# Half of the inverse norms by a reciprocal, a root on ScalarE and one Newton round, and PSUM copies for the recurrence's first group

## The chip, the cores and the metric

The kernel runs as one program on all 8 cores of one Trainium2 chip. Each core takes 4 of the 32 batch items, and the cores exchange nothing. The metric is the device time of the slowest core in microseconds (us). Of the engines, PE (TensorE) multiplies matrices into PSUM, DVE (VectorE) and POOL (GpSimd) work elementwise, ACT (ScalarE) copies and evaluates functions, and SP issues most DMAs.

## The reference

An image of 96x96 becomes 36 patch tokens of 256 features; 32 text tokens are put behind them. A gated delta rule runs over these 68 tokens in 16 heads of 16 dimensions, and then a mixture of 8 experts (2 chosen) with a shared expert follows.

```python
q, k = l2norm(qkv[0]), l2norm(qkv[1]); v = qkv[2]
alpha, beta = sigmoid(x @ Wg.T + bg), sigmoid(x @ Wb.T + bb)
def step(S, (q, k, v, a, b)):                      # S: 16 x 16 for each head
    Sk = S @ k
    S = a * (S - b * outer(Sk, k)) + b * outer(v, k)
    return S, S @ q
h = h + scan(step, 0, layernorm(h)) @ Wout.T
h = h + moe(layernorm(h))
```

## The kernel before

The tokens are two tiles, i = 0 (36 image tokens for each batch item, 144 in all) and i = 1 (32 text tokens, 128 in all). The recurrence is the part that runs one step after another. It works on 128 lanes (4 batch items, 16 heads, 2 halves of 8 rows) and takes 4 tokens at a time as a chunk, 9 chunks of the image and then 8 of the text, numbered g = 0 to 16 in `chunk`. For every chunk DVE multiplies the state `S` by the chunk's solved keys (`prod`, L1308), sums that to `W` (L1314), multiplies `W` by the chunk's end keys (`terms`, L1323) and sums that to the next state (`S`, L1330). Each needs the one before. Chunk 0 has no state yet and copies `W` (L1304).

The solved keys lie in `X`, the end keys in `kend`, both in SBUF. Chunks are solved in groups (`GROUPS`): image chunks 0 to 2, 3 to 5, 6 to 8, text chunks 0 to 2 and 3 to 7. DVE solves (0, 0), (0, 1) and (1, 0) in seven steps each (`solves`, L347, L360, L367), POOL the other two. ACT copies solved keys and end keys of all groups but the first into PSUM (`cells`, L881 and L882; a tile of PSUM is called `bank` in every row), at the chunks that `CELLS_AT` names. DVE takes these copies from the second chunk of a group on, and the SBUF tiles for the first.

The order of every engine is written out by hand. On DVE a chunk has five gaps, and `spread` puts other work into them: (0, 1, 4) is the image tile, chunk 1, gap 4, which is behind the state's sum; gap 0 is behind `prod`, gaps 1 and 2 are behind `W`, gap 3 is behind `terms`. Engines meet at semaphores: `dve_newton` counts steps of the inverse norms, `act_cells` copies into PSUM, `act_neg` ACT's part of `prod` (a negated value column, L868), `act_decay` ACT's part of `terms` (L855).

The inverse norms are 1/sqrt of sums of squares `n2`. The image keys' (36 columns) are computed ahead of the recurrence. The other 100 columns (image queries, text keys and queries) follow inside it: `inverse_norms(1)` makes a first guess from the bits (L1219, L1220) and three Newton rounds of three instructions (L1216 to L1218). They stand in chunk 0, gap 4 and chunk 1, gap 0. POOL waits for them in `query_decays`, and the text couplings use them in chunk 3.

For the experts, the reciprocal deviations of a tile are spread by PE over the partitions into PSUM, ACT copies them to `rstd_all` (`deviations`, L811), and DVE multiplies by that copy (`normalised`, L1179, and `scaled`, L1448). The router's logits go to PSUM bank 0, which holds these statistics too. The routing weights `comb` of the image tile go through DRAM and come back spread over the partitions, and the experts' hidden values are weighted by them (`weighted`).

Of the kernel before, what the change touches and what calls it, by code (L numbers as in the profile page):

```python
# [95 lines left out]
POOL_SOLVES = ((0, 2), (1, 1))  # L96
CELL_BANK = {(0, 1): 1, (0, 2): 2, (1, 0): 5, (1, 1): 6}
CELL_GROUPS = tuple(CELL_BANK)
CELL_MOST = 512 // (2 * C * DH)
CELLS_AT = {(0, 3): (0, 1), (0, 6): (0, 2), (1, 0): (1, 0), (1, 3): (1, 1)}  # L100

# [42 lines left out]
def fused_block(nc, patches, txt, consts, w_patch, w_qkvg, w_out, w_router, w_up, w_down, w_shared_up,  # L144
                w_shared_down, outs):
    with ExitStack() as ctx:
# [64 lines left out]
        n2, inv, newt = (sb(n, [P, NORMS]) for n in ("n2", "inv", "newt"))  # L211
        bits = sb("bits", [P, NORMS], I32)
        key_norms = [inv[:, NORMS_AT[i][0]:NORMS_AT[i][0] + STEPS[i]] for i in range(TILES)]
# [80 lines left out]
        def by_batch(n, i):  # L294
# [12 lines left out]
            for n in ("k_stored", "q_stored", "v_stored", "k_in", "q_in", "v_in", "out_stored"))  # L307
# [4 lines left out]
                             "pe_last_down", "pe_h1"))  # L312
        (act_sq, act_rstd, act_k, act_q, act_v, act_ksq, act_qsq, act_lane_rstd, act_guard, act_cells, act_tanh, act_gate, act_neg,
         act_decay, act_sums, act_turned, act_t9, act_hs, act_h1) = (
            sem(n) for n in ("act_sq", "act_rstd", "act_k", "act_q", "act_v", "act_ksq", "act_qsq", "act_lane_rstd",
                             "act_guard", "act_cells", "act_tanh", "act_gate", "act_neg", "act_decay", "act_sums", "act_turned", "act_t9",
                             "act_hs", "act_h1"))
# [140 lines left out]
        def _(pe):  # L458
# [142 lines left out]
            def router(i):  # L601
                s = SUB[i]
                pe.wait_ge(dve_x2, i + 1)
                if i == 0:
                    pe.wait_ge(ld_router, 16)
                for part in range(PARTS[i]):
                    at = LOGITS + part * 16
                    matmuls(bank[0][0:s, at:at + E + 1],
                            [(x2[i][:, d, part * s:(part + 1) * s], wr[:, d, :]) for d in range(KD)],
                            pe_router if part == PARTS[i] - 1 else None)  # L610
# [184 lines left out]
        def _(act):  # L795
# [13 lines left out]
            def deviations(i):  # L809
                act.wait_ge(pe_rstd, i + 1)  # L810
                act.activation(rstd_all[i][:], stats(1, i)[:, RSTD:RSTD + TOK[i]], ACT.Copy).then_inc(act_rstd, 1)  # L811

            def lane_deviations(i):
                t = STEPS[i]
                sums = bank[RSTD_BANK[i]]
                act.wait_ge(pe_lane_rstd, i + 1)
                act.activation(rstd_l[i][:], sums[:, 0:t], ACT.Copy).then_inc(act_lane_rstd, 1)
                copies = guard_l[:, i * STEPS[0]:i * STEPS[0] + (i + 1) * t].rearrange("p (m t) -> p m t", m=i + 1)
                act.activation(copies, sums[:, t:2 * t].unsqueeze(1).to_broadcast([P, i + 1, t]), ACT.Copy,
                               scale=EPS_N2).then_inc(act_guard, 1)  # L820

            def projected(dst, at, i, ready, done):
# [48 lines left out]
            def cells(i, grp):  # L871
# [274 lines left out]
        def _(dve):  # L1146
# [52 lines left out]

            def inverse_norms(turn):  # L1200


                start = NEWTON * turn
                cols = (slice(0, STEPS[0]), slice(STEPS[0], NORMS))[turn]
                squares, guess, half_step, raw = n2[:, cols], inv[:, cols], newt[:, cols], bits[:, cols]
# [10 lines left out]
                newton = [lambda: dve.tensor_tensor(half_step, guess, guess, ALU.mult),  # L1216
                          lambda: dve.scalar_tensor_tensor(half_step, half_step, -0.5, squares, ALU.mult, ALU.mult),
                          lambda: dve.scalar_tensor_tensor(guess, half_step, 1.5, guess, ALU.add, ALU.mult)]  # L1218
                runs = [lambda: dve.tensor_scalar(raw, squares.bitcast(I32), 1, None, ALU.logical_shift_right),  # L1219
                        lambda: dve.tensor_scalar(guess.bitcast(I32), raw, -1, MAGIC, ALU.mult, ALU.add), *newton * 3]  # L1220
                return [step(k, run) for k, run in enumerate(runs)]
# [62 lines left out]
            def chunk(i, c, fill):  # L1284
# [56 lines left out]
            def routing(i):  # L1341
# [257 lines left out]
```

## Time and profile before

| | us |
|---|---|
| median of the runs | 133.71 |
| the runs | 132.97, 133.71, 137.85 |
| the profiled execution, its time | 132.65 |
| its span (first to last instruction, slowest core) | 130.6 |
| spans of the 8 cores | 128.7 to 130.6 |
| DVE busy | 95.0 |
| PE busy | 93.2 |
| POOL busy | 64.4 |
| ACT busy | 30.4 |

The profile shows the slowest core of one execution; 2.05 us of that execution's time lie outside the span. Busy time is an average over very different stretches, so the order in time counts for more than the shares.

### The profile page before, as it was taken

To read this page: it belongs to the slowest core of one execution; us is meant where nothing else is said; L and a number is where in the kernel's file an instruction comes from. 1 tells how busy PE (TensorE), PEld (TensorE's weight loads), DVE (VectorE), ACT (ScalarE), POOL (GpSimd) and SP (SyncE) were. 2 spreads that over 40 slices of the span, in tenths; PEclk is the share of its full clock that TensorE was granted. 3 is DMA by queue.
4 is the path that set the end of the run, shared out by engine and by line. 5 is a ranking of instruction groups with operands and counts; after the bars stand their busy time and mean duration, and the time that the engine had idled before them with its cause. 6 is when DMAs were issued, how large, how long until landed. Compare 5 with 4: busy or idle time off the path is not lost.

```text
span 130.6 us, 2562 instructions; the slowest of 8 cores (128.7 to 130.6 us)
## 1 busy us (share of the span) xinstructions
PE 93.2 (71%) x924; PEld 86.4 (66%) x924; DVE 95.0 (73%) x223; ACT 30.4 (23%) x92; POOL 64.4 (49%) x125
## 2 busy tenths in 40 slices
PE   6966969720200006997998887699967899999991
PEld 6955959520100006997988776598956799899980
DVE  1003472599999999999999989999989932474252
ACT  3001452241001312242142035534300011261200
POOL 3000231599858997888768875344089700100000
PEclk9999995996555555799999999999999999999999
DMA  3993235774389999400000000000400001000001
GB/s 85 229 273 133 61 65 137 149 174 128 48 222 291 298 345 337 176 3 0 0 0 5 0 0 3 0 5 2 203 0 5 0 0 41 4 5 0 0 0 40
DMA packets 10679, 11.32 MB, mean 87 GB/s; under 512 B 6956, under 2 KB 9132, under 8 KB 10412
## 3 DMA queue, kind: packets, MB, share of 16 engines
q1 hardware_dynamic: 9548, 9.79, 26.9%
q10 hardware_dynamic: 1120, 1.39, 3.5%
q8 instruction: 7, 0.11, 0.3%
q14 instruction: 4, 0.03, 0.1%
HBM read 9.91 MB, written 1.27 MB: 86 GB/s over the span
## 4 chain that ended last, share of the span: by engine, by line
DVE 37%; PE 23%; issue 15%; DMA 11%; POOL 8%; ACT 2%; SPq 1%; DVEq 0%; POOLq 0%
PE bank L461 18%; DVE S L1330 6%; DVE W L1314 5%; DMA patch_room<-w_patch 5%; DVE terms L1323 5%; DVE prod L1308 5%; PE bank L657 4%; DMA wq_room<-comb_d 3%; DVE dve_room L360 2%; POOL read L1082 2%; DMA comb_d<-comb 2%; DVE X L367 2%; POOL heads_room L1099 2%; POOL read L1090 1%; POOL rstd L979 1%
## 5 line engine op out<-in xcount | busy, mean ns | idle before, releaser
L461 PE MATMUL bank<-read,cst 128*128 128x128 f32 (+1 forms) x120 | 16.0, 299 | 16.6 <-POOL read L1090 16.6
L1082 POOL TENSOR_TENSOR read<-S,qdec 128x256 f32<-128x256 f32 x32 | 21.9, 691 | 11.9 <-DVE terms L1323 8.6
L461 PEld LDWEIGHTS bank<-read,cst 128*128 128x128 f32 x120 | 15.6, 214 | 17.1 <-issue 16.2
L705 PE MATMUL bank<-mean_w 128*128 128x128 f32 x100 | 14.3, 304 | 1.1 <-DVE mean_w L1147 1.1
L705 PEld LDWEIGHTS bank<-mean_w 128*128 128x128 f32 x100 | 13.5, 217 | 1.2 <-DVE mean_w L1147 1.1
L979 POOL TENSOR_TENSOR rstd<-vare,minus_half 72x2 f32<-72x2 f32 (+1 forms) x4 | 2.5, 631 | 21.8 <-DVE vare L1174 21.8
L1330 DVE TENSOR_REDUCE S<-terms 128x128 f32<-128x640 f32 x16 | 13.0, 812 | 0.2
L855 ACT ACTIVATE terms<-S,gam 128x128 f32<-128x128 f32 x15 | 7.9, 526 | 19.5 <-DVE S L1330 19.5
L461 PE MATMUL bank<-x,wu 128*128 128x144 f32 (+1 forms) x80 | 10.7, 285 | 1.4 <-ACT heads_room L904 1.1
L1314 DVE TENSOR_REDUCE W<-prod 128x32 f32<-128x544 f32 x16 | 11.4, 711 | 0.4
L461 PEld LDWEIGHTS bank<-x,wu 128*128 128x128 f32 x80 | 10.1, 191 | 2.0 <-ACT heads_room L904 1.3
L657 PE MATMUL bank<-heads_room,wd 128*128 128x144 f32 x64 | 9.2, 294 | 2.4 <-POOL heads_room L1099 1.5
L657 PEld LDWEIGHTS bank<-heads_room,wd 128*128 128x128 f32 x64 | 8.2, 190 | 3.2 <-POOL heads_room L1099 1.7
L461 PE MATMUL bank<-xc,wq_room 128*32 128x36 f32 (+3 forms) x112 | 9.4, 257 | 0.5 <-DVE xc L1168 0.5
L1090 POOL TENSOR_TENSOR read<-W,PQ 128x128 f32<-128x128 f32 x17 | 8.1, 474 | 2.0 <-DVE PQ L1273 2.0
L461 PEld LDWEIGHTS bank<-xc,wq_room 128*32 128x32 f32 (+1 forms) x112 | 8.3, 162 | 0.8 <-DVE xc L1168 0.8
L1461 DVE SCALAR_TENSOR_TENSOR out_s<-bank,comb,out_s 128x256 f32<-128x256 f32 x9 | 4.4, 484 | 6.1 <-PE bank L461 6.1
L868 ACT ACTIVATE prod<-X 128x32 f32<-128x32 f32 x16 | 4.1, 258 | 16.7 <-DVE W L1314 12.1
L461 PE MATMUL bank<-wd,patch_room 128*128 128x256 f32 x32 | 7.7, 379 | 0.0
L1281 DVE TENSOR_REDUCE o_lane<-read 128x32 f32<-128x640 f32 x6 | 7.3, 1248 | 0.0
L461 PE MATMUL bank<-xc,wu 128*128 128x128 f32 (+1 forms) x48 | 6.6, 283 | 0.0
L1323 DVE TENSOR_TENSOR terms<-W,kend 128x512 f32<-128x512 f32 x7 | 6.3, 905 | 0.1
(130 smaller groups left out, 179.8 us busy)
## 6 DMA issues: line engine op xcount, KB each, us to landing
wu<-w_up SPq DMA_DIRECT2D x1, 2048.0 KB, 11.6
wd<-w_down SPq DMA_DIRECT2D x1, 2048.0 KB, 18.8
wq_room<-comb_d SPq DMA_DIRECT2D x1, 648.0 KB, 4.3
patch_room<-w_patch ACTq DMA_DIRECT2D x2, 256.0 KB, 4.7
wsu<-w_shared_up SPq DMA_DIRECT2D x1, 512.0 KB, 12.0
patch_room<-patches SPq DMA_DIRECT2D x3, 144.0 KB, 4.5
kin<-k_d SPq DMA_DIRECT2D x1, 384.0 KB, 4.5
qin<-q_d SPq DMA_DIRECT2D x1, 384.0 KB, 4.3
```

Source lines behind the costliest of these rows:

```text
L461: mm = pe.matmul(dst, l, r, start=(n == 0), stop=(n == len(pairs) - 1))
L657: mm = pe.matmul(bank[5 + blk][:, 0:t], wd[:, e, f, cols] if e < E else wsd[:, f, cols], hs[0][:, e, f, :], start=(n == 0 and f == 0), sto ...
L705: pe.matmul(bank[3][:, 0:P], mean_w[:], mean_w[:], start=True, stop=True)
L855: act.activation(terms[:, :, :, C], S[:, g], ACT.Copy, scale=gam[i][:, c, C - 1, 0:1])\
L1082: pool.tensor_tensor(read[:, c, dims], S[:, g, :, dims].rearrange("p r j -> p j r").unsqueeze(3) .to_broadcast([P, half, ROWS, C]), qdec[i ...
L1090: pool.tensor_tensor(read[:, c, DH:DH + C], W[i][:, c].rearrange("p r s -> p s r").unsqueeze(3).to_broadcast([P, C, ROWS, C]), PQ[i][:, c] ...
L1281: dve.tensor_reduce(o_lane[i][:, :, c * C:(c + 1) * C], read[:, c].rearrange("p x r c -> p r c x"), AX.X, ALU.add).then_inc(dve_o, 1)
L1308: dve.tensor_tensor(prod[:, :, :, 0:DH], S[:, g].unsqueeze(2).to_broadcast(shape), keys.unsqueeze(1).to_broadcast(shape), ALU.mult)\
L1314: dve.tensor_reduce(W[i][:, c], prod[:], AX.X, ALU.add, negate=True).then_inc(dve_w, 1)
L1323: dve.tensor_tensor(terms[:, :, :, 0:C], W[i][:, c].unsqueeze(2).to_broadcast(shape), ends.unsqueeze(1).to_broadcast(shape), ALU.mult)\
L1330: dve.tensor_reduce(S[:, g + 1], terms[:], AX.X, ALU.add).then_inc(dve_S, 1)
L1461: dve.scalar_tensor_tensor(out_s[1][:], bank[5 + n % 2][0:TOK[1], 0:D], comb[1][:, 0, e:e + 1], out_s[1][:], ALU.mult, ALU.add).then_inc(d ...
```

## The change

The 100 later inverse norms are no longer guessed from bits. DVE takes the reciprocal of `n2`, ACT takes its root (which needs another function table, loaded just ahead and changed back just behind), and DVE does one Newton round. The first group's solved keys and end keys are copied into PSUM too, and the first chunk of the other groups uses its copies as well (all but the last group). The copies of groups (0, 1), (0, 2) and (1, 0) stand one chunk earlier on ACT, and DVE's steps of solving (0, 1) are placed closer together. `normalised` reads the deviations straight from PSUM, and ACT's copy comes behind it.

```diff
-NEWTON = 2 + 3 * 3
-KEYS_END, QUERIES_END = (NEWTON, 2 * NEWTON), (2 * NEWTON, 2 * NEWTON)
+NEWTON, ROOT_STEPS = 2 + 3 * 3, 1 + 3
+KEYS_END, QUERIES_END = (NEWTON, NEWTON + ROOT_STEPS), (NEWTON + ROOT_STEPS,) * TILES
+LOGITS_BANK = (7, 0)
-CELL_BANK = {(0, 1): 1, (0, 2): 2, (1, 0): 5, (1, 1): 6}
+CELL_BANK = {(0, 0): 6, (0, 1): 1, (0, 2): 2, (1, 0): 5, (1, 1): 6}
+CELL_FROM = {(0, 0): 0, (0, 1): 0, (0, 2): 0, (1, 0): 0, (1, 1): 1}
-CELLS_AT = {(0, 3): (0, 1), (0, 6): (0, 2), (1, 0): (1, 0), (1, 3): (1, 1)}
+CELLS_AT = {(0, 2): (0, 1), (0, 5): (0, 2), (0, 8): (1, 0), (1, 3): (1, 1)}
...
 def router(i):
                 if i == 0:
                     pe.wait_ge(ld_router, 16)
+                else:
+                    pe.wait_ge(act_rstd, i + 1)
-                    matmuls(bank[0][0:s, at:at + E + 1],
+                    matmuls(bank[LOGITS_BANK[i]][0:s, at:at + E + 1],
...
 def deviations(i):                      # ACT
-                act.wait_ge(pe_rstd, i + 1)
+                act.wait_ge(dve_x2, i + 1)
+            def roots():
+                act.wait_ge(dve_newton, NEWTON + 1)
+                act.activation(inv[:, FIRST_NORMS:NORMS], newt[:, FIRST_NORMS:NORMS], ACT.Sqrt).then_inc(act_root, 1)
 def cells(i, grp):                      # ACT
-                act.wait_ge(dve_PQ, (i + 1) * C)
+                if grp or i:
+                    act.wait_ge(dve_PQ, (i + 1) * C)
+                if (i, grp) == (1, 1):
+                    act.wait_ge(dve_terms, GROUPS[0][0][1])
+                act.activation(ends, kend[i][:, a:b], ACT.Copy).then_inc(act_cells, 1)
                 act.activation(keys, X[i][:, a:b, :, ROWS:], ACT.Copy).then_inc(act_cells, 1)
-                act.activation(ends, kend[i][:, a:b], ACT.Copy).then_inc(act_cells, 1)
...
             queries(1)
+            cells(0, 0)
+            act.preload_act_table_set("sqrt_and_others")
+            roots()
+            act.preload_act_table_set("silu_and_others")
             for c in range(CHUNKS[0]):
...
 def normalised(i):                      # DVE
-                dve.wait_ge(act_rstd, i + 1)
-                dve.tensor_tensor(x2[i][:], xc[i][:], rstd_all[i][:].unsqueeze(1).to_broadcast([P, KD, TOK[i]]),
-                                  ALU.mult).then_inc(dve_x2, 1)
+                dve.wait_ge(pe_rstd, i + 1)
+                dve.tensor_tensor(x2[i][:], xc[i][:],
+                                  stats(1, i)[:, RSTD:RSTD + t].unsqueeze(1).to_broadcast([P, KD, t]), ALU.mult)\
+                   .then_inc(dve_x2, 1)
...
+            def other_inverse_norms():
+                squares, guess, half_step = (ap[:, FIRST_NORMS:NORMS] for ap in (n2, inv, newt))
+                def step(k, run):
+                    def part():
+                        if k == 0:
+                            dve.wait_ge(dve_n2, 2)
+                        elif k == 1:
+                            dve.wait_ge(act_root, 1)
+                        else:
+                            dve.wait_ge(dve_newton, NEWTON + k)
+                        run().then_inc(dve_newton, 1)
+                    return part
+                runs = [lambda: dve.reciprocal(half_step, squares), *newton(squares, guess, half_step)]
...
 def chunk(i, c, fill):                  # DVE
-                if (i, grp) in CELL_BANK and not first and c < cell_end(i, grp):
-                    n = c - GROUPS[i][grp][0]
+                n, cells_done = c - GROUPS[i][grp][0], 2 * CELL_GROUPS.index((i, grp))
+                in_bank = CELL_FROM[i, grp] <= n < CELL_MOST
+                if in_bank:
                     keys, ends = (ap[:, n] for ap in cell_operands(i, grp))
-                    if n == 1:
-                        dve.wait_ge(act_cells, 2 * CELL_GROUPS.index((i, grp)) + 2)
+                    if n == CELL_FROM[i, grp] and g:
+                        dve.wait_ge(act_cells, cells_done + 2)
                 if first:
-                    dve.wait_ge(pool_kend, group_no(i, grp) + 1)
+                    if g == 0:
+                        dve.wait_ge(act_cells, cells_done + 2)
+                    elif not in_bank:
+                        dve.wait_ge(pool_kend, group_no(i, grp) + 1)
...
-            spread(other_norms, [(0, 0, 4)] * 5 + [(0, 1, 0)] * 6)
-            spread(solving(0, 1), [(0, 1, 1), (0, 1, 3), (0, 1, 3), (0, 2, 0), (0, 2, 1), (0, 2, 3), (0, 2, 4)])
+            spread(other_norms, [(0, 0, 3)] + [(0, 1, 0)] * 3)
+            spread(solving(0, 1), [(0, 1, 1), (0, 1, 1), (0, 1, 3), (0, 1, 3), (0, 1, 4), (0, 2, 0), (0, 2, 1)])
```

On DVE, from chunk 0's `terms` to chunk 1's `W`, before (`n` is `n2`, `newt` the half step of a Newton round). Behind the last row two more rounds of the same three instructions follow, and then `W`:

```order
L1323 TENSOR_TENSOR terms<-W,kend 128x128x4 [waits pool_kend,dve_w]
L1197 TENSOR_TENSOR n<-bank,guard_l 128x100 [waits act_guard,pe_n2]
L1330 TENSOR_REDUCE S<-terms 128x128 [waits dve_terms]
L1219 TENSOR_SCALAR bits<-n 128x100 [waits dve_n2]
L1220 TENSOR_SCALAR inv<-bits 128x100 [waits dve_newton]
L1216 TENSOR_TENSOR newt<-inv 128x100 [waits dve_newton]
L1217 SCALAR_TENSOR_TENSOR newt<-newt,n 128x100 [waits dve_newton]
L1218 SCALAR_TENSOR_TENSOR inv<-newt,inv 128x100 [waits dve_newton]
L1308 TENSOR_TENSOR prod<-S,X 128x32x16 [waits dve_S]
```

and now, up to chunk 1's `W`:

```order
L1361 TENSOR_TENSOR terms<-W,bank 128x128x4 [waits act_cells,dve_w]
L1214 TENSOR_TENSOR n<-bank,guard_l 128x100 [waits act_guard,pe_n2]
L1254 RECIPROCAL newt<-n 128x100 [waits dve_n2]
L1368 TENSOR_REDUCE S<-terms 128x128 [waits dve_terms]
L1343 TENSOR_TENSOR prod<-S,bank 128x32x16 [waits dve_S]
L1218 TENSOR_TENSOR newt<-inv 128x100 [waits act_root]
L1219 SCALAR_TENSOR_TENSOR newt<-newt,n 128x100 [waits dve_newton]
L1220 SCALAR_TENSOR_TENSOR inv<-newt,inv 128x100 [waits dve_newton]
L1349 TENSOR_REDUCE W<-prod 128x32 [waits act_neg,dve_prod]
```

The reciprocal stands ahead of the state's sum, the one round behind `prod`, where it waits for ACT; `terms` and `prod` read a bank and `terms` waits for ACT's copies.

On ACT, behind the text queries, before (`heads_room` holds projected rows and their squares):

```order
L824 ACTIVATE heads_room<-bank 128x2x4x32 [waits pe_q]
L833 ACTIVATE heads_room<-bank 128x2x4x32
L868 ACTIVATE prod<-X 128x32 [waits dve_X]
L855 ACTIVATE terms<-S,gam 128x128 [waits pool_gam,dve_S]
L868 ACTIVATE prod<-X 128x32 [waits dve_w,dve_X]
```

and now:

```order
L832 ACTIVATE heads_room<-bank 128x2x4x32 [waits pe_q]
L841 ACTIVATE heads_room<-bank 128x2x4x32
L892 ACTIVATE bank<-kend 128x192 [waits pool_kend,dve_X]
L893 ACTIVATE bank<-X 128x192
L948 ACT_TABLE_LOAD
L828 ACTIVATE inv<-newt 128x100 [waits dve_newton]
L950 ACT_TABLE_LOAD
L876 ACTIVATE prod<-X 128x32 [waits dve_X]
L863 ACTIVATE terms<-S,gam 128x128 [waits pool_gam,dve_S]
```

Two copies, two table loads and the root stand ahead of the negated values of chunk 1.

Further on ACT, chunks 2 and 3, before:

```order
L868 ACTIVATE prod<-X 128x32 [waits dve_w,dve_X]
L855 ACTIVATE terms<-S,gam 128x128 [waits pool_gam,dve_S]
L868 ACTIVATE prod<-X 128x32 [waits dve_w,dve_X]
L855 ACTIVATE terms<-S,gam 128x128 [waits pool_gam,dve_S]
L881 ACTIVATE bank<-X 128x192 [waits dve_PQ,pool_kend,dve_X]
L882 ACTIVATE bank<-kend 128x192
```

and now:

```order
L876 ACTIVATE prod<-X 128x32 [waits dve_w,dve_X]
L863 ACTIVATE terms<-S,gam 128x128 [waits pool_gam,dve_S]
L892 ACTIVATE bank<-kend 128x192 [waits dve_PQ,pool_kend,dve_X]
L893 ACTIVATE bank<-X 128x192
L876 ACTIVATE prod<-X 128x32 [waits dve_w,dve_X]
L863 ACTIVATE terms<-S,gam 128x128 [waits pool_gam,dve_S]
```

The copies of group (0, 1) moved from behind chunk 3's decay to behind chunk 2's, with the end keys first.

## Rows read from the trace of the kernel before

**Rows 1.** Page, 40 slices of the span: VectorE and the DMA engines, in tenths

```profile
DVE  1003472599999999999999989999989932474252
...
DMA  3993235774389999400000000000400001000001
```

**Rows 2.** Timeline of DVE, chunks 0 to 3 and 6: start us, us, what

```profile
27.71 0.56 DVE L1304 COPY W<-X 128x32 f32<-128x32 f32 x1
28.31 1.22 DVE L1323 TENSOR_TENSOR terms<-W,kend 128x512 f32<-128x512 f32 x1
...
30.34 0.32 DVE L1219 TENSOR_SCALAR bits<-n 128x100 int32<-128x100 int32 x1
...
31.17 0.40 DVE L1216 TENSOR_TENSOR newt<-inv 128x100 f32<-128x100 f32 x1
...
32.59 1.21 DVE L1308 TENSOR_TENSOR prod<-S,X 128x512 f32<-128x512 f32 x1
33.72 0.25 DVE L1216 TENSOR_TENSOR newt<-inv 128x100 f32<-128x100 f32 x1
...
35.72 0.70 DVE L1314 TENSOR_REDUCE W<-prod 128x32 f32<-128x544 f32 x1
...
44.00 1.07 DVE L1308 TENSOR_TENSOR prod<-S,X 128x512 f32<-128x512 f32 x1
...
56.80 0.73 DVE L1308 TENSOR_TENSOR prod<-S,X 128x512 f32<-128x512 f32 x1
```

**Rows 3.** DVE groups from 24 to 80 us: xcount, busy us, mean ns, idle

```profile
L1330 DVE TENSOR_REDUCE S<-terms 128x128 f32<-128x640 f32 x12 | 9.8, 814 | 0.2
...
L1323 DVE TENSOR_TENSOR terms<-W,kend 128x512 f32<-128x512 f32 x6 | 5.7, 944 | 0.1
L1308 DVE TENSOR_TENSOR prod<-S,X 128x512 f32<-128x512 f32 x6 | 5.1, 849 | 0.2
L1308 DVE TENSOR_TENSOR prod<-S,bank 128x512 f32<-128x512 f32 x6 | 4.1, 680 | 0.1
L1323 DVE TENSOR_TENSOR terms<-W,bank 128x512 f32<-128x512 f32 x6 | 4.1, 678 | 0.0
```

**Rows 4.** DVE's reciprocals by tile: ns min/median/max, starts, forms

```profile
L1393 DVE RECIPROCAL rden<-den x2: 203/220/238, 85.6 to 116.5; 72x16 f32<-72x16 f32 x1, 128x8 f32<-128x8 f32 x1
...
L1402 DVE RECIPROCAL rsum<-esum x2: 153/155/157, 86.9 to 117.1; 72x2 f32<-72x2 f32 x1, 128x1 f32<-128x1 f32 x1
```

**Rows 5.** Timeline of ACT: table load, a copy into PSUM, the deviations' copy

```profile
0.74 1.28 ACT L796 ACT_TABLE_LOAD   x1 [0.74 <-PEq L1589]
...
44.40 0.42 ACT L881 ACTIVATE bank<-X 128x192 f32<-128x192 f32 x1
...
78.19 0.29 ACT L811 ACTIVATE rstd_all<-bank 128x144 f32<-128x144 f32 x1 [2.01 <-PE bank L461]
```

**Rows 6.** Timeline of POOL: first work on query norms, first read-out, last solve

```profile
35.88 0.27 POOL L1044 TENSOR_TENSOR first_q<-gam,inv 128x36 f32<-128x36 f32 x1 [0.20 <-DVE inv L1218]
...
39.66 0.69 POOL L1090 TENSOR_TENSOR read<-W,PQ 128x128 f32<-128x128 f32 x1 [2.01 <-DVE PQ L1273]
...
49.83 0.47 POOL L367 TENSOR_TENSOR X<-X,pool_room 128x72 f32<-128x72 f32 x1
```

**Rows 7.** Timeline of DVE around the image tile's normalisation

```profile
74.69 0.45 DVE L1168 TENSOR_TENSOR xc<-h,bank 128x288 f32<-128x288 f32 x1
...
78.51 1.46 DVE L1179 TENSOR_TENSOR x<-xc,rstd_all 128x288 f32<-128x288 f32 x1 [0.34 <-ACT rstd_all L811]
79.90 0.68 DVE L1308 TENSOR_TENSOR prod<-S,X 128x512 f32<-128x512 f32 x1
```

**Rows 8.** Timeline of PE: heads of the image tile turned

```profile
69.11 0.71 PE L586 MATMUL bank<-o_lane,cst 128*32 128x72 f32 x32 [0.76 <-DVE o_lane L1281]
```

**Rows 9.** Chain that ended last, 87.5 to 95.2 us: start us, us

```profile
87.66 2.95 DMA comb_d<-comb
...
90.67 4.29 DMA wq_room<-comb_d
```

More of the change, by code:

```diff
@@ L211, in fused_block @@
         n2, inv, newt = (sb(n, [P, NORMS]) for n in ("n2", "inv", "newt"))
-        bits = sb("bits", [P, NORMS], I32)
+        bits = sb("bits", [P, FIRST_NORMS], I32)
         key_norms = [inv[:, NORMS_AT[i][0]:NORMS_AT[i][0] + STEPS[i]] for i in range(TILES)]
@@ L312, in fused_block @@
                              "pe_last_down", "pe_h1"))
-        (act_sq, act_rstd, act_k, act_q, act_v, act_ksq, act_qsq, act_lane_rstd, act_guard, act_cells, act_tanh, act_gate, act_neg,
+        (act_sq, act_rstd, act_k, act_q, act_v, act_ksq, act_qsq, act_lane_rstd, act_guard, act_cells, act_root, act_tanh, act_gate, act_neg,
          act_decay, act_sums, act_turned, act_t9, act_hs, act_h1) = (
             sem(n) for n in ("act_sq", "act_rstd", "act_k", "act_q", "act_v", "act_ksq", "act_qsq", "act_lane_rstd",
-                             "act_guard", "act_cells", "act_tanh", "act_gate", "act_neg", "act_decay", "act_sums", "act_turned", "act_t9",
+                             "act_guard", "act_cells", "act_root", "act_tanh", "act_gate", "act_neg", "act_decay", "act_sums", "act_turned", "act_t9",
                              "act_hs", "act_h1"))
@@ L1177, in normalised @@
             def normalised(i):
-                dve.wait_ge(act_rstd, i + 1)
-                dve.tensor_tensor(x2[i][:], xc[i][:], rstd_all[i][:].unsqueeze(1).to_broadcast([P, KD, TOK[i]]),
-                                  ALU.mult).then_inc(dve_x2, 1)
+                t = TOK[i]
+                dve.wait_ge(pe_rstd, i + 1)
+                dve.tensor_tensor(x2[i][:], xc[i][:],
+                                  stats(1, i)[:, RSTD:RSTD + t].unsqueeze(1).to_broadcast([P, KD, t]), ALU.mult)\
+                   .then_inc(dve_x2, 1)
             def gate_logits(i):
@@ L1198, in guarded, with newton, first_inverse_norms @@
                    .then_inc(dve_n2, 1)
[L1200 to L1205, printed above, removed]
+            def newton(squares, guess, half_step):
+                return [lambda: dve.tensor_tensor(half_step, guess, guess, ALU.mult),
+                        lambda: dve.scalar_tensor_tensor(half_step, half_step, -0.5, squares, ALU.mult, ALU.mult),
+                        lambda: dve.scalar_tensor_tensor(guess, half_step, 1.5, guess, ALU.add, ALU.mult)]
+            def first_inverse_norms():
+                squares, guess, half_step = (ap[:, 0:FIRST_NORMS] for ap in (n2, inv, newt))
                 def step(k, run):
@@ L1209, in part @@
                         if k:
-                            dve.wait_ge(dve_newton, start + k)
+                            dve.wait_ge(dve_newton, k)
                         else:
-                            dve.wait_ge(dve_n2, turn + 1)
+                            dve.wait_ge(dve_n2, 1)
                         run().then_inc(dve_newton, 1)
                     return part
[L1216 to L1220, printed above, removed]
+                runs = [lambda: dve.tensor_scalar(bits[:], squares.bitcast(I32), 1, None, ALU.logical_shift_right),
+                        lambda: dve.tensor_scalar(guess.bitcast(I32), bits[:], -1, MAGIC, ALU.mult, ALU.add),
+                        *newton(squares, guess, half_step) * 3]
+                return [step(k, run) for k, run in enumerate(runs)]
+            def other_inverse_norms():
[11 more added lines that the diff above has]
+                runs = [lambda: dve.reciprocal(half_step, squares), *newton(squares, guess, half_step)]
                 return [step(k, run) for k, run in enumerate(runs)]
@@ L1356, in logits @@
                     dve.wait_ge(pe_router, i + 1)
-                    dve.tensor_copy(lg[i][:], bank[0][0:s, LOGITS:LOGITS + 16 * n].rearrange("p (h e) -> p h e", h=n)
+                    dve.tensor_copy(lg[i][:], bank[LOGITS_BANK[i]][0:s, LOGITS:LOGITS + 16 * n].rearrange("p (h e) -> p h e", h=n)
                                     [:, :, 0:E + 1]).then_inc(dve_lg, 1)
@@ L1473, in _ @@
             guarded(0)
-            keys_norms, other_norms = inverse_norms(0), inverse_norms(1)
+            keys_norms, other_norms = first_inverse_norms(), other_inverse_norms()
             for part in (keys_norms[:5] + [lambda: gate_logits(0)] + keys_norms[5:] + [lambda: centred(0, 1)]
```

## The prediction

> **What bounds the kernel now.** I read the page's slices first. VectorE is busy nine tenths or more in nearly every slice from about 26 us to 100 us, of a span of 130.6 us [rows 1]. Then the timeline of that engine from the recurrence's start, where there is almost no idle time: the four instructions of a chunk follow each other and whatever lies in a gap adds its whole length [rows 2]. Last the chain that ended last: behind the recurrence's image half it goes through the image tile's normalisation on VectorE [rows 7], the routing weights, and two DMAs that take 2.95 and 4.29 us [rows 9], whatever comes before them. So a microsecond saved on VectorE between 28 and 80 us should reach the end, as long as no other engine is late there. The time of the profiled execution is 132.65 us for the span of 130.6.
>
> **The Newton rounds.** The eleven instructions on 100 columns fill 30.34 to 32.59 and 33.72 to 35.72, with chunk 1's `prod` between [rows 2]: 2.25 + 2.00 = 4.25 us, all on the path. Four instructions replace them. The reciprocal of 100 columns is not in the trace; the nearest are 0.155 us for 1 or 2 elements and 0.203 and 0.238 for 8 and 16 [rows 4]. The slope between 8 and 16 is 0.035/8 = 4.4 ns, between 2 and 16 it is 0.083/14 = 6 ns, so 84 more elements make 0.61 to 0.74 us, with an upper bound of 1.0 should the slope be 9 ns; I take 0.75, the longer slope being from the larger difference. The one round costs what a round costs. The first of the old ones took from 31.17 to 32.59, 1.42 us, the two later ones 1.00 each (2.00 together) [rows 2]. The new round falls at about 31.6 us, nearest to the first, so I take 1.4. Saving 4.25 - 0.75 - 1.4 = 2.1; bounds 1.8 and 2.75.
>
> The root itself is on ScalarE. It needs the reciprocal (at about 30.15 us) and its result is due when chunk 1's `prod` ends, with the state's sum (0.81) and `prod` (0.68 from a bank) between, about 1.5 us of VectorE [rows 3]. A copy of 144 columns takes 0.29 us there [rows 5], so the root costs nothing if its table is in place. ScalarE gets to the copies when group (0, 0) is solved at 27.71 [rows 2], takes up to 0.42 for each of two [rows 5], and is free at 28.5. A load is 1.28 us [rows 5]: done at 29.8, ahead of the reciprocal. After the root the second load runs 30.5 to 31.8, and the negated values of chunk 1, queued behind it, end at about 32.1 (0.3 us, as for the other copies). `W` of chunk 1 wants them at about 33.0. Cover 0.9 us; cost nothing.
>
> The Trainium skill speaks against this (ScalarE: Activation LUTs, What ACT_TABLE_LOAD costs): a load of 1.28 us is followed by a drain of about 1.38, some 2.66 for each switch. The row has the same 1.28 [rows 5], but nothing was due on ScalarE for ten microseconds behind it, so the trace shows no drain and denies none. By that page `W` of chunk 1 would wait 1.4 us more and the sum be that much less.
>
> **Operands from PSUM.** From 24 to 80 us, `terms` with `kend` takes 944 ns on average and with a bank 678; `prod` with `X` 849, with a bank 680 [rows 3]. All six of those `terms` move to a bank: chunks 0, 1, 2, 3, 6 and 9. That is 6 x 0.266 = 1.6 us. Of the six `prod`, five move; the sixth is chunk 12's at 79.90, which takes 0.68 [rows 7]. So 5.1 - 0.68 - 5 x 0.68 = 1.0 us. Together 2.6. Most of it lies in chunks 0 to 3, where the slow ones are (1.22, 1.21, 1.07) [rows 2].
>
> Against it stands the new wait in chunk 0: `terms` needs both copies, at about 28.5, instead of starting at 28.31. It costs 0.2, and behind it on VectorE is everything. The later copies have room: those of (0, 1) can start when the solve ends at chunk 2, and `terms` and the state's sum, about 1.5 us, cover 0.8 of copying. Those of (0, 2) need POOL's solve, which ended at 50.3 [rows 6] while chunk 6 begins at 56.80 [rows 2]; VectorE would be there some 4 us sooner, still behind that solve, and POOL, which waited 2.01 us for the query couplings before its first read-out [rows 6], is sooner too. Net 2.6 - 0.2 = 2.4. Bounds: 2.6, and 1.2 if the delay that SBUF operands meet moves to neighbouring instructions.
>
> The Trainium skill has a rule here too (VectorE: DVE Perf Modes, The TRN2 errata): a PSUM source costs VectorE about 120 cycles of fixed time where an SBUF source costs 58. By that the eleven moved instructions would lose 11 x 0.065 = 0.7 us, an estimate from that page. The trace disagrees: 678 and 680 ns with a bank, 680 for the SBUF form where nothing delays it. The measurement decides.
>
> **Solving (0, 1) closer together.** Seven steps as before, now in chunks 1 and 2. Keys and first product, and first difference and second product, now stand next to each other although one needs the other; I give each pair 0.1 us, 0.2 in all. The query couplings in chunk 1, gap 4, wait for POOL's `gq`, which POOL starts right after `first_q` at 35.88; POOL waited only 0.20 us for the norms there [rows 6], so POOL's own queue sets it. VectorE would be there at about 36.6, as `gq` lands: nothing, or a few tenths.
>
> **The image tile's normalisation.** `x2` waited 0.34 us for ScalarE's copy and then took 1.46 us, while a subtraction of the same shape from a bank took 0.45 [rows 7]. Reading the bank saves 0.34 + 1.0 = 1.35 (bounds 0.34 and 1.35). The copy of 0.29 us [rows 5] comes behind it and is needed one `prod` later, which hides it. In the text tile the copy, the product and the scaling change places, and the sum is the same but for a hand-over: -0.1.
>
> **The sum.** 2.1 + 2.4 - 0.2 + 1.35 - 0.1 = 5.55 us. What is late next? PE turned the image heads at 69.11 after waiting 0.76 us for VectorE [rows 8]; its sums start when POOL's read-outs allow, and POOL gains only the 2 us of its wait at first and the rest later, so PE could be some tenths late, but behind it the residual has slack. POOL's and the DMAs' work behind 80 us only follows. So 132.65 - 5.55 = 127.1 for an execution like the profiled one. The two undisturbed runs are 132.97 and 133.71, the profiled one 132.65; their mean of 133.1 lies 0.45 above it. I predict 127.5 us.
>
> **Rivals.**
>
> *The delay moves instead of going.* The slow SBUF operands are slow where POOL is busy too, and POOL has the same work to do. If its instructions now meet the Newton round, the solve steps and their neighbours, the operands give 1.2 - 0.2, Newton 1.8, `x2` 0.8: 3.6 - 0.3 = 3.3, so 132.65 - 3.3 + 0.45 = 129.8. For it: one and the same Newton instruction took 0.40 and 0.25 us [rows 2]. Against it: instructions with a bank show no spread to speak of (678 and 680 mean). 17 in 100.
>
> *A switch of tables costs more than its load.* Then chunk 1's `W` waits for the negated values. What the row shows is the load's own 1.28 us [rows 5], not when the next instruction can start. If as much again passes before that, the first switch is over at 28.5 + 2.56 = 31.1, the root at 31.4, just in time for the round, the second switch at 34.0 and the negated values at 34.3: 1.3 us late, 127.5 + 1.3 = 128.8. Against it: the cover of 0.9 us takes most of a smaller one. 10 in 100. The drain that the Trainium skill gives (ScalarE: Activation LUTs, What ACT_TABLE_LOAD costs) would be such a case.
>
> *Slower than before.* The one load in the trace ran at 0.74 us with the DMA engines three tenths busy; now the loads fall at 28 to 32 us, where they are four to seven tenths busy [rows 1]. If a load has to share what the DMAs use, its length t decides: `W` waits until 28.5 + 2t + 0.6 against 33.0, so it costs from t = 1.95 us on, and the whole gain of 5.55 is gone at t = 4.7, nearly four times the row. At t = 6 it gives 127.5 + 8.1 = 135.6. Nothing in the profile speaks for such a load. 3 in 100.
>
> *The gaps were not the limit.* If PE or POOL had been the real pace of the image half, the gain up to 67 us would be lost and only `x2` stay: 133.1 - 1.35 = 131.7. Against it VectorE's row of nines, and POOL and PE waiting for it [rows 6, 8]. 4 in 100.
>
> **How the numbers follow.** The forecast has the remaining 66 in 100. Its own range adds the bounds: at best 2.75 + 2.6 + 1.35, less the 0.2 for the pairs, = 6.5 and with a little relief for the solve steps 7, so 126.1; at worst about 4.5, so 128.6. The whole range is 126.0 to 129.9; it takes in the first two rivals and leaves out the last two. Two per cent, about what a measurement here can tell from no change, is 131.0 against the median of 133.71. The forecast and the first two rivals lie below it, less something for surprises: 0.91 faster, 0.06 within, 0.03 slower.
>
> **What would show it.** In the profile after: four instructions from the reciprocal on in place of eleven, the reciprocal at about 0.75 us; no idle time on VectorE ahead of the Newton round and ahead of chunk 1's `W`; chunk 3's `prod` at about 40.8 instead of 44.00; `terms` and `prod` of the moved chunks near 0.68; `x2` at about 0.45 us; the weights' DMA about 5.5 us sooner than 87.66. Wrong would be: `terms` of chunk 0 waiting well beyond 28.5, two table loads with a gap behind them, or an x2 that is early while the DMA is not.

## The result and the profile after

The changed kernel takes 129.09 us in the median (128.52 to 129.56, 4 runs), the kernel before 133.59. The ratio of the two is 0.967 (95% interval 0.961 to 0.972), or 4.4 us less; it leaves out one run of before, 137.85, which lies 3% above the other three. The prediction was 127.5 with a range of 126.0 to 129.9.

The profiled execution took 129.42 us. It can't simply be set against the 132.65 of before, because the slowest core is another one and its recurrence starts 1.6 us later; over the cores of the two executions that start lies between 26.0 and 29.7 us. So I measure one stretch, from the start of chunk 0's copy of `W` to the end of the routing weights (`comb`), behind which only the DMAs, the experts and the text tile's end follow. In the median of the eight cores it takes 59.95 us before and 55.38 after, and on all eight the same within 0.04 us. That is 4.57 us less. On the cores shown it runs from 27.71 [rows 2] and from 29.32 to the end of these instructions, before and after:

```profile
87.09 0.54 DVE L1383 TENSOR_TENSOR comb<-chosen,rsum 72x16 f32<-72x16 f32 x1
```

```profile
84.15 0.54 DVE L1421 TENSOR_TENSOR comb<-chosen,rsum 72x16 f32<-72x16 f32 x1
```

What follows behind it, to the last instruction of VectorE, is 40.32 and 40.36 us (median of the cores).

VectorE after, chunks 0 and 1 and the start of chunk 3, answering to [rows 2] (start us, us, what):

```profile
29.32 0.57 DVE L1339 COPY W<-X 128x32 f32<-128x32 f32 x1
30.01 0.69 DVE L1361 TENSOR_TENSOR terms<-W,bank 128x512 f32<-128x512 f32 x1
...
30.90 0.78 DVE L1254 RECIPROCAL newt<-n 128x100 f32<-128x100 f32 x1
31.60 0.76 DVE L1368 TENSOR_REDUCE S<-terms 128x128 f32<-128x640 f32 x1
32.39 0.69 DVE L1343 TENSOR_TENSOR prod<-S,bank 128x512 f32<-128x512 f32 x1
33.00 0.80 DVE L1218 TENSOR_TENSOR newt<-inv 128x100 f32<-128x100 f32 x1
33.83 0.67 DVE L1219 SCALAR_TENSOR_TENSOR newt<-newt,n 128x100 f32<-128x100 f32 x1
34.54 0.26 DVE L1220 SCALAR_TENSOR_TENSOR inv<-newt,inv 128x100 f32<-128x100 f32 x1
34.72 0.71 DVE L1349 TENSOR_REDUCE W<-prod 128x32 f32<-128x544 f32 x1
...
42.30 0.69 DVE L1343 TENSOR_TENSOR prod<-S,bank 128x512 f32<-128x512 f32 x1
```

From the copy of `W` to chunk 3's `prod` it is 12.98 us, before 16.29: 3.31 less, where the forecast had 3.2 (40.8 for 44.00). The wait for the copies is small (`terms` starts 0.69 us behind the start of `W`'s copy, before 0.60). The reciprocal takes 0.78. The one Newton round takes 1.72 (33.00 to 34.72), and its first two instructions take most of it: 0.80 and 0.67 against 0.26 for the third. No idle time stands ahead of the round or of `W`. While the first two ran, POOL worked on the query products:

```profile
32.19 2.19 POOL L1005 TENSOR_TENSOR qk_prod<-heads_room 128x64 f32<-128x64 f32 x4
```

ScalarE over the same time, answering to [rows 5]:

```profile
29.32 0.34 ACT L892 ACTIVATE bank<-kend 128x192 f32<-128x192 f32 x1 [0.36 <-DVE X L369]
29.59 0.32 ACT L893 ACTIVATE bank<-X 128x192 f32<-128x192 f32 x1
29.92 1.28 ACT L948 ACT_TABLE_LOAD   x1
31.71 0.29 ACT L828 ACTIVATE inv<-newt 128x100 f32<-128x100 f32 x1 [0.51 <-DVE newt L1254]
32.02 1.28 ACT L950 ACT_TABLE_LOAD   x1
33.31 0.26 ACT L876 ACTIVATE prod<-X 128x32 f32<-128x32 f32 x1
```

Both table loads take 1.28 us and the next instruction starts 0.01 us behind the second one. The root waited 0.51 us for the reciprocal, not for its table, and the negated values end at 33.57, 1.15 us ahead of `W`.

VectorE's groups from 24 to 80 us, answering to [rows 3] (count, busy us, mean ns, idle):

```profile
L1361 DVE TENSOR_TENSOR terms<-W,bank 128x512 f32<-128x512 f32 x12 | 8.2, 680 | 0.2
L1343 DVE TENSOR_TENSOR prod<-S,bank 128x512 f32<-128x512 f32 x11 | 7.5, 683 | 0.2
...
L1343 DVE TENSOR_TENSOR prod<-S,X 128x512 f32<-128x512 f32 x1 | 1.6, 1648 | 0.0
...
L1361 DVE TENSOR_TENSOR terms<-W,kend 128x512 f32<-128x512 f32 x1 | 0.7, 669 | 0.0
```

Those with a bank take 680 and 683 ns on average. One `prod` from SBUF is left in this window, chunk 12's, and it takes 1.65 us. Here it is with the normalisation ahead of it, answering to [rows 7]:

```profile
75.62 0.45 DVE L1195 TENSOR_TENSOR x<-xc,bank 128x288 f32<-128x288 f32 x1
75.99 1.65 DVE L1343 TENSOR_TENSOR prod<-S,X 128x512 f32<-128x512 f32 x1
77.56 0.45 DVE L1486 TENSOR_TENSOR heads_room<-bank,rstd_all 128x288 f32<-128x288 f32 x1
```

and POOL at the same time:

```profile
74.83 1.21 POOL L1097 TENSOR_TENSOR read<-S,qdec 128x256 f32<-128x256 f32 x2
76.00 0.40 POOL L1105 TENSOR_TENSOR read<-W,PQ 128x128 f32<-128x128 f32 x1
76.36 0.72 POOL L1068 TENSOR_TENSOR qdec<-qin,first_q 128x320 f32<-128x320 f32 x1
```

The normalisation takes 0.45 us as forecast. But the `prod` behind it, at 75.99, ends at 77.64; if it then took its usual 0.68, it began at about 76.96, near the end of POOL's run of read-outs and query work (77.08). Before, the normalisation had waited in the same way and the `prod` behind it had taken 0.68 [rows 7]. Taken together they took 2.07 us before and 2.02 after.

The first of the routing weights' DMAs, answering to [rows 9]; from the copy of `W` it starts at 55.40 us, before at 59.95:

```profile
84.72 2.27 DMA comb_d<-comb
```

### The profile page after: what moved, and what is told of

It reads as the page before. It is cut to its first block, busy times and chain, and to the rows that moved or that the text cites. A ratio compares the mean times of both kernels' runs of the same rounds, so it can differ in the third digit from the quotient of the medians.

```text
span 127.6 us, 2557 instructions; the slowest of 8 cores (124.1 to 127.6 us)
## 1 busy us (share of the span) xinstructions
PE 94.0 (74%) x924; PEld 87.1 (68%) x924; DVE 90.9 (71%) x216; ACT 33.8 (26%) x97; POOL 60.9 (48%) x125
## 4 chain that ended last, share of the span: by engine, by line
DVE 33%; PE 19%; issue 8%; DMA 5%; POOL 4%; ACT 1%; DVEq 0%; POOLq 0%; ACTq 0%; SPq 0%
PE bank L463 15%; DVE S L1368 7%; DVE terms L1361 6%; DVE W L1349 6%; PE bank L661 4%; DVE prod L1343 4%; DMA wq_room<-comb_d 4%; POOL heads_room L1114 2%; DMA comb_d<-comb 2%; DVE X L369 1%; POOL read L1097 1%; DVE dve_room L362 1%; DVE o_lane L1315 1%; POOL read L1105 1%; DVE x L1195 1%
## 5 line engine op out<-in xcount | busy, mean ns | idle before, releaser
L1097 POOL TENSOR_TENSOR read<-S,qdec 128x256 f32<-128x256 f32 x32 | 20.9, 660 | 12.5 <-DVE terms L1361 9.6
L463 PE MATMUL bank<-xc,wq_room 128*32 128x36 f32 (+3 forms) x112 | 10.0, 262 | 0.5 <-DVE xc L1183 0.5
L1361 DVE TENSOR_TENSOR terms<-W,bank 128x512 f32<-128x512 f32 x15 | 10.2, 680 | 0.2
L1343 DVE TENSOR_TENSOR prod<-S,bank 128x512 f32<-128x512 f32 x14 | 9.6, 684 | 0.3
L1105 POOL TENSOR_TENSOR read<-W,PQ 128x128 f32<-128x128 f32 x17 | 7.4, 433 | 0.6 <-DVE PQ L1307 0.6
```

The source lines that it names most:

```text
L463: mm = pe.matmul(dst, l, r, start=(n == 0), stop=(n == len(pairs) - 1))
L1097: pool.tensor_tensor(read[:, c, dims], S[:, g, :, dims].rearrange("p r j -> p j r").unsqueeze(3) .to_broadcast([P, half, ROWS, C]), qdec[i ...
L1105: pool.tensor_tensor(read[:, c, DH:DH + C], W[i][:, c].rearrange("p r s -> p s r").unsqueeze(3).to_broadcast([P, C, ROWS, C]), PQ[i][:, c] ...
L1343: dve.tensor_tensor(prod[:, :, :, 0:DH], S[:, g].unsqueeze(2).to_broadcast(shape), keys.unsqueeze(1).to_broadcast(shape), ALU.mult)\
L1361: dve.tensor_tensor(terms[:, :, :, 0:C], W[i][:, c].unsqueeze(2).to_broadcast(shape), ends.unsqueeze(1).to_broadcast(shape), ALU.mult)\
```

## The experiments

Every kernel below was run on all cores. What is compared is the stretch of its profiled execution, the median of the eight cores; each core lies within 0.05 us of it, in e2, e5 and e7 within 0.2. In the code cuts `...` stands for lines left out.

| kernel | stretch, us | against the changed kernel |
|---|---|---|
| before | 59.95 | +4.57 |
| changed | 55.38 | |
| e1_newton_old | 56.72 | +1.34 |
| e2_x2_old | 55.75 | +0.37 |
| e3_first_sbuf | 57.09 | +1.71 |
| e4_loads | 56.93 | +1.55 |
| e8_others | 56.17 | +0.79 |
| e5_text_cells | 54.40 | -0.98 |
| e6_newton_psum | 55.02 | -0.36 |
| e7_both | 54.06 | -1.32 |
| e9_best | 53.66 | -1.72 |

**e1_newton_old: the Newton rounds undone alone.**

```diff
...
-                runs = [lambda: dve.reciprocal(half_step, squares), *newton(squares, guess, half_step)]
+                runs = [lambda: dve.tensor_scalar(raw, squares.bitcast(I32), 1, None, ALU.logical_shift_right),
+                        lambda: dve.tensor_scalar(guess.bitcast(I32), raw, -1, MAGIC, ALU.mult, ALU.add),
+                        *newton(squares, guess, half_step) * 3]
...
-            act.preload_act_table_set("sqrt_and_others")
-            roots()
-            act.preload_act_table_set("silu_and_others")
...
-            spread(other_norms, [(0, 0, 3)] + [(0, 1, 0)] * 3)
+            spread(other_norms, [(0, 0, 4)] * 5 + [(0, 1, 0)] * 6)
```

> The changed kernel with the eleven old instructions for the later norms at their old places, no root and no table loads; all else as changed. From the start of chunk 0's copy to the end of the routing weights the kernel before takes 59.95 us and the changed one 55.38, on every core. In the changed trace reciprocal and round take 0.70 + 1.72 = 2.42 us against 4.25 before. If the gain is what the instructions themselves took: +1.8, to 57.2, and about 130.9 us. If the Newton round is only slow because POOL is at work then, and the old rounds would now meet POOL less or more: between +1.2 and +2.6.

Measured: +1.34, in the second case's span and off the first case's 1.8. The old instructions now fill 31.48 to 33.73 and 34.32 to 35.98, 3.91 us in place of 4.25:

```profile
31.48 0.32 DVE L1250 TENSOR_SCALAR bits<-n 128x100 int32<-128x100 int32 x1
...
32.30 0.40 DVE L1215 TENSOR_TENSOR newt<-inv 128x100 f32<-128x100 f32 x1
...
33.73 0.68 DVE L1341 TENSOR_TENSOR prod<-S,bank 128x512 f32<-128x512 f32 x1
34.32 0.25 DVE L1215 TENSOR_TENSOR newt<-inv 128x100 f32<-128x100 f32 x1
...
35.20 0.26 DVE L1215 TENSOR_TENSOR newt<-inv 128x100 f32<-128x100 f32 x1
...
35.98 0.71 DVE L1347 TENSOR_REDUCE W<-prod 128x32 f32<-128x544 f32 x1
```

The first round is as slow as ever (1.43), the second and third take 0.88 and 0.78. POOL's query products end at 34.39 in this run. So the rounds that were dropped are the two that stand behind these products and aren't slow, and the one that is left in the changed kernel falls beside them (1.72). The reciprocal and the round of the changed kernel take 0.70 + 1.72 = 2.42 us of VectorE's path; 3.91 - 2.42 = 1.49, of which 1.34 arrive at the end of the stretch.

**e2_x2_old: the normalisation reads ScalarE's copy again.**

```diff
-                dve.wait_ge(pe_rstd, i + 1)
+                dve.wait_ge(act_rstd, i + 1)
-                                  stats(1, i)[:, RSTD:RSTD + t].unsqueeze(1)...
+                                  rstd_all[i][:].unsqueeze(1)...
```

(and ScalarE's copy waits for `pe_rstd` again)

> The changed kernel with the normalisation reading ScalarE's copy in SBUF again, and the copy ahead of it. Theory A (the delay by POOL moved from the normalisation to the prod behind it, which still reads SBUF only): the normalisation takes about 1.45 again, that prod 0.68 instead of 1.65, the wait of 0.3 comes back, and the stretch from chunk 0's copy to the routing weights grows by 0.3 to 0.45 only, to about 55.8. Theory B, the forecast's (1.35 us saved there and something else is late): it grows by 1.35, to 56.7.

Measured: +0.37, as theory A has it. Its two instructions:

```profile
74.75 1.46 DVE L1195 TENSOR_TENSOR x<-xc,rstd_all 128x288 f32<-128x288 f32 x1 [0.34 <-ACT rstd_all L815]
...
76.14 0.68 DVE L1343 TENSOR_TENSOR prod<-S,X 128x512 f32<-128x512 f32 x1
```

The 1.46 is back and the `prod` is at 0.68. So the change won about the idle 0.34 us here and no more.

**e3_first_sbuf: no copies of the first group.**

```diff
-CELL_BANK = {(0, 0): 6, (0, 1): 1, (0, 2): 2, (1, 0): 5, (1, 1): 6}
+CELL_BANK = {(0, 1): 1, (0, 2): 2, (1, 0): 5, (1, 1): 6}
...
-            cells(0, 0)
...
```

> The changed kernel without the copies of group (0, 0): chunks 0 to 2 read SBUF. If the PSUM operands gave what the rows of before show (terms 0.54, 0.28 and 0.43, prod 0.53, less 0.1 for the wait): +1.7, stretch 57.1. If the delay moves on to neighbouring instructions with two SBUF operands, as it did behind the normalisation: +0.3 to 1.0, stretch 55.7 to 56.4.

Measured: +1.71, the number of the first case, which is what the rows of before add up to. The instructions:

```profile
29.02 1.22 DVE L1356 TENSOR_TENSOR terms<-W,kend 128x512 f32<-128x512 f32 x1
...
31.94 0.77 DVE L1340 TENSOR_TENSOR prod<-S,X 128x512 f32<-128x512 f32 x1
32.63 0.57 DVE L1215 TENSOR_TENSOR newt<-inv 128x100 f32<-128x100 f32 x1
...
35.91 0.74 DVE L1356 TENSOR_TENSOR terms<-W,kend 128x512 f32<-128x512 f32 x1
...
37.04 0.59 DVE L362 TENSOR_TENSOR dve_room<-X,A 128x144 f32<-128x144 f32 x1
...
38.28 0.52 DVE L369 TENSOR_TENSOR X<-X,dve_room 128x144 f32<-128x144 f32 x1
...
41.08 1.12 DVE L1356 TENSOR_TENSOR terms<-W,kend 128x512 f32<-128x512 f32 x1
```

It isn't the same instructions that are slow, though. `terms` of chunks 0 and 2 are at 1.22 and 1.12 as before, but chunk 1's `prod` takes only 0.77 for the 1.21 of before, and its `terms` 0.74 for 0.96. The four instructions of the expectation, less the wait, give about 1.0 of the 1.71. Most of the rest stands on three steps of solving (0, 1) between them, 0.59, 0.52 and 0.43 for 0.43, 0.29 and 0.22 in the changed kernel. So the delay did fall on neighbours as well, and that the sum came out as added up is in part chance.

**e4_loads: two more table loads behind the root.**

```diff
             act.preload_act_table_set("silu_and_others")
+            act.preload_act_table_set("sqrt_and_others")
+            act.preload_act_table_set("silu_and_others")
```

> The changed kernel with two more table loads behind the root. The changed trace shows loads of 1.28 us with the next instruction right behind them, and the negated values 1.15 us ahead of chunk 1's W. If a load costs 1.28 and no more: 2 x 1.28 - 1.15 = +1.4, stretch 56.8. If a switch has a hidden part of about the same length again: +3 or more. If nothing waits for ScalarE there: 0.

Measured: +1.55. Each load is 1.28 and runs into the next, and `W` waits 1.46 us:

```profile
32.08 1.28 ACT L950 ACT_TABLE_LOAD   x1
33.37 1.28 ACT L951 ACT_TABLE_LOAD   x1
34.66 1.28 ACT L952 ACT_TABLE_LOAD   x1
35.95 0.26 ACT L876 ACTIVATE prod<-X 128x32 f32<-128x32 f32 x1
```

```profile
36.32 0.72 DVE L1351 TENSOR_REDUCE W<-prod 128x32 f32<-128x544 f32 x1 [1.46 <-ACT prod L876]
```

So `W` does wait once ScalarE is late, and the cover of 1.15 us is real; a switch costs its 1.28 and nothing to be seen behind it.

**e8_others: the remaining parts undone** (first chunks of three groups from SBUF, copies and solve steps at the old places).

```diff
-CELL_FROM = {(0, 0): 0, (0, 1): 0, (0, 2): 0, (1, 0): 0, (1, 1): 1}
-CELLS_AT = {(0, 2): (0, 1), (0, 5): (0, 2), (0, 8): (1, 0), (1, 3): (1, 1)}
+CELL_FROM = {(0, 0): 0, (0, 1): 1, (0, 2): 1, (1, 0): 1, (1, 1): 1}
+CELLS_AT = {(0, 3): (0, 1), (0, 6): (0, 2), (1, 0): (1, 0), (1, 3): (1, 1)}
...
```

> The changed kernel with the parts undone that are left: copies of groups (0, 1), (0, 2) and (1, 0) at their old places and used from the second chunk on, the steps of solving (0, 1) at their old places. The stretch from chunk 0's copy to the routing weights is 4.57 us shorter in the changed kernel; the undone Newton part gave back 1.34, the first group's operands 1.71, the normalisation 0.37. If the parts add up, this one gives the remaining 1.15: stretch 56.5. If they hang together (the delay by POOL falls on what is left): clearly less or more, 0.7 or 1.6.

Measured: +0.79, near the lower case (0.7). The four parts undone one by one give back 1.34 + 1.71 + 0.37 + 0.79 = 4.21 of 4.57 us. The other 0.36 belongs to no single part. One place where the parts hang together is chunk 1's `prod`: it takes 1.21 in the kernel before and 0.68 to 0.77 in each of these four. How the rest of the 0.36 comes about isn't shown.

**e5_text_cells, e6_newton_psum, e7_both, e9_best: what the delay by POOL is still worth.** Two edits alone, then both together, then a third with them:

```diff
# e5: the last group's first chunk from PSUM too
-CELL_FROM = {(0, 0): 0, (0, 1): 0, (0, 2): 0, (1, 0): 0, (1, 1): 1}
+CELL_FROM = {(0, 0): 0, (0, 1): 0, (0, 2): 0, (1, 0): 0, (1, 1): 0}
-CELLS_AT = {(0, 2): (0, 1), (0, 5): (0, 2), (0, 8): (1, 0), (1, 3): (1, 1)}
+CELLS_AT = {(0, 2): (0, 1), (0, 5): (0, 2), (0, 8): (1, 0), (1, 2): (1, 1)}
# e6: a second copy of the root, and the half step, in PSUM
+                act.activation(bank[4][:, 128:228], newt[:, FIRST_NORMS:NORMS], ACT.Sqrt).then_inc(act_root, 1)
...
-                runs = [lambda: dve.reciprocal(half_step, squares), *newton(squares, guess, half_step)]
+                runs = [lambda: dve.reciprocal(half_step, squares),
+                        *newton(squares, guess, bank[4][:, 228:328], bank[4][:, 128:228])]
# e9: e5, e6 and
-            spread(query_couplings(0), [(0, 1, 4)] * C)
+            spread(query_couplings(0), [(0, 2, 0)] * C)
```

> The changed kernel with the last group's copies taken one chunk earlier and used from its first chunk on, so that chunk 12's prod and terms read a bank like the others. If the 0.97 us that this prod takes beyond 0.68 is a wait for POOL's instructions that a bank operand doesn't meet, and no instruction with two SBUF operands follows close behind: -0.95, stretch 54.4, about 128.1 us. If the wait moves on once more: 0 to -0.3. If ScalarE's copies come too late there: VectorE waits ahead of that prod and nothing is won.

Measured: -0.98, the first case. The `prod` behind the normalisation reads a bank:

```profile
74.34 0.46 DVE L1195 TENSOR_TENSOR x<-xc,bank 128x288 f32<-128x288 f32 x1
74.72 0.68 DVE L1343 TENSOR_TENSOR prod<-S,bank 128x512 f32<-128x512 f32 x1
...
75.31 0.45 DVE L1486 TENSOR_TENSOR heads_room<-bank,rstd_all 128x288 f32<-128x288 f32 x1
```

The wait is gone, not moved: the next instructions read a bank or are sums. The time was 127.78 us in the median; the ratio to before is 0.960 (0.955 to 0.964), that of the changed kernel on the same chip 0.967 (0.963 to 0.971).

> The changed kernel with a second copy of the root and the half step of the later norms' round in PSUM, so that each of its three instructions has one operand in SBUF and one in a bank; one more activation of 0.29 us on ScalarE. If the round's 1.72 us is a wait for POOL: about 0.85, so -0.85, less what moves to the next solve step with two SBUF operands: -0.3 to -0.85, stretch 54.5 to 55.1. If the round is slow for another reason: 0.

Measured: -0.36, at the small end of the first case. The round itself fell from 1.72 to 0.83 us, but 0.43 of it came back as a wait for POOL at the query couplings:

```profile
33.35 0.26 DVE L1220 TENSOR_TENSOR bank<-bank,inv 128x100 f32<-128x100 f32 x1
33.65 0.27 DVE L1221 SCALAR_TENSOR_TENSOR bank<-bank,n 128x100 f32<-128x100 f32 x1
33.95 0.26 DVE L1222 SCALAR_TENSOR_TENSOR inv<-bank,inv 128x100 f32<-128x100 f32 x1
34.18 0.72 DVE L1351 TENSOR_REDUCE W<-prod 128x32 f32<-128x544 f32 x1
...
38.46 0.47 DVE L1309 TENSOR_TENSOR PQ<-bank,gq 128x9 f32<-128x9 f32 x4 [0.43 <-POOL gq L1062]
```

> Both of these in one kernel. If each takes away a wait of its own they add up: -1.25 to -1.8, stretch 53.6 to 54.1, about 127.5 us. If something else is late by then (POOL's read-outs, PE's sums): the smaller part only.

Measured: -1.32, which is the two together (-0.98 - 0.36 = -1.34); 127.54 us in the median.

> The changed kernel itself, for comparison on the same chip: stretch 55.38, about 129.1 us.

The changed kernel, run beside these three: 55.38 again, 128.65 us in the median.

> The last group's copies and the Newton round with PSUM operands together, and the query couplings of the image behind chunk 2's prod instead of ahead of it, where VectorE waited 0.43 us for POOL. If that wait just goes: stretch 53.6 to 53.7, about 127.2 us. If POOL is the bound by now, its read-outs start later and PE's sums with them, and nothing is won: 54.06 or more.

Measured: 53.66, the first case: -0.40 against e7_both. The couplings no longer wait:

```profile
37.17 0.68 DVE L1345 TENSOR_TENSOR prod<-S,bank 128x512 f32<-128x512 f32 x1
...
38.04 0.46 DVE L1309 TENSOR_TENSOR PQ<-bank,gq 128x9 f32<-128x9 f32 x4
```

That the gain is just the wait of 0.43 is chance, though. At chunk 3's `W` VectorE is 0.99 us ahead of e7_both, since some instructions with two SBUF operands behind the couplings now run undelayed (`gi`, L1278, 0.28 for 0.72); by chunk 6's `prod` 0.41 is left, since others are held up in their place (`dve_room`, L362, 0.72 for 0.37). On another chip, where the kernel before took 132.85 us, it took 126.76 in the median; the ratio to before is 0.953 (0.950 to 0.956), against 0.967 (0.963 to 0.971) for the changed kernel on its chip.

## Why the prediction was right, and where it was off

The time lay in the range, near its upper end, and VectorE's path was the limit as forecast. One term failed: the stretch fell by 4.57 us where the sum has 5.65 for it (the 0.1 of the text tile lies behind it), and 0.98 of the 1.08 that is missing is the normalisation's; the misses of the other steps nearly cancel. Another 0.4 us of the time's miss is the base: 133.1 in the forecast, while 129.09/0.967 gives 133.5. At 129.09 the time is above 128.6, the forecast's own worst case, in the part of the range that the rivals gave it, so the hit owes something to the width. That worst case doesn't follow from the stated lower bounds either (1.8 + 1.0 + 0.34 - 0.3 = 2.8 us), nor the upper bound of 2.75 for Newton from its terms (4.25 - 0.61 - 1.00 = 2.64). By its steps:

- *What bounds.* Right. What was cut from VectorE's path before 80 us reached the routing weights, on all cores, and what lies behind didn't change (40.32 and 40.36). The rival that the gaps were not the limit is out.
- *Newton.* The term was mis-sized: 2.1 forecast. (The 100 columns are about three quarters of all 136, not the half of the title.) In place, VectorE's path went from 4.25 to 0.70 + 1.72 = 2.42, which is 1.83 less and just within the bound of 1.8; taken back alone (e1) the part is worth 1.34, below it. The reciprocal was right (0.75 and 0.78). The round was taken at 1.4 and is 1.72 (why it is slower than the first of the old ones isn't shown); and the eleven old instructions would take 3.91 by now, not 4.25, since what they meet of POOL's work shifts.
- *Root and table loads.* Right: nothing waits, with 1.15 us of cover where 0.9 was worked out. In the trace the next instruction starts 0.01 us behind the load, and in e4 two more loads cost 1.55 us. The page that speaks against it, the Trainium skill (ScalarE: Activation LUTs, What ACT_TABLE_LOAD costs), has 1.28 us for the load, as here, and a drain of about 1.38 behind it, which the traces don't show; by that page e4 would have cost about 2 x 2.66 - 1.15 = 4.2 us, an estimate.
- *Operands from PSUM.* Right in size. For the first group the rows of before gave 1.6 to 1.7 and e3 gives 1.71, in part by chance, as said there. For the other groups' first chunks with the solve steps they gave 0.8 - 0.2 = 0.6 and e8 gives 0.79. An operand in a bank costs VectorE next to nothing here (680 and 683 ns against 669 to 680 for an SBUF form that nothing delays), so the fixed extra of the Trainium skill (VectorE: DVE Perf Modes, The TRN2 errata) isn't seen.
- *The normalisation.* This step failed. It said that reading the bank saves 0.34 + 1.0 = 1.35; e2 shows 0.37. The 1.0 was a wait beside POOL, and the next instruction, chunk 12's `prod`, has two operands in SBUF as well and took it over: the normalisation fell from 1.46 to 0.45, the `prod` rose from 0.68 to 1.65. The 0.34 of ScalarE's copy was really won. That is the rival "the delay moves instead of going" at one place, where that rival still left a saving of 0.8, and it is nearly the whole miss of the stretch. I had priced [rows 7] by the instruction that was slow instead of asking which one with two SBUF operands comes next.
- *The text tile.* -0.1 forecast. PE waits 0.46 us at that place now where it waited 0.27, and VectorE waits 0.41 for ScalarE's copy ahead of the scaling; the scaling starts 2.21 us behind the variance, before 2.03. So about -0.2, too little to be seen in the time.
- *The rest,* 0.36 us, belongs to the parts together and was in no term. It happens to make up for half of what Newton lacks.

The slower rival, loads that stretch while DMAs run, is out: both loads took 1.28 us.

## What to carry to other kernels

When an instruction is slow because another engine holds it up, price a cure by the next instruction that can be held up in the same way. Here the wait was gone where none followed within it (e5), and otherwise it moved (e2). An engine freed of some work can next wait for whoever it was just ahead of: with the Newton round cured, VectorE stood at POOL's query work, and with four small instructions moved by one gap the stretch was 0.40 us shorter (e9).

## What the runs showed of the hardware

An instruction of VectorE with two SBUF operands was held up while POOL worked through several of its own: chunk 12's `prod` lost 0.97 us. POOL had two instructions left in its run, and by the times above the `prod` began about when the second of them ended (POOL's spans are rough). With one operand in a bank it lost nothing (0.68, e5), and the Newton round fell from 1.72 to 0.83 us (e6). The Trainium skill (SBUF — State Buffer, Who interferes with whom) has the rule that an instruction of VectorE with two SBUF inputs contends with one of GpSimd that reads SBUF and that one with a single SBUF input does not, and the runs agree; the contention there is an exclusive lock. Why the `prod` got in only behind the second instruction isn't explained: the Newton round's first instruction ended at 33.80, while POOL's four query products ran on to 34.38, so there VectorE got in between. That it is POOL that holds VectorE up is read from these times and from the cure by a bank; no run takes POOL's work away.
